# Dense stage of a two-layer graph network: seeded y banks, a joint power for x and x1, and the mean products on another engine

**Profile.** The page is one execution under the profiler, slowest core; times in us unless marked ns, Lnnn a source line. Parts: engine busy times, 40 slices in busy tenths (PEclk is TensorE's granted clock), DMA queues, the critical chain, the costliest instruction groups (busy, mean ns, idle before and its releaser), DMA issues. The chain is left out here.

```text
span 4028.2 us, 66639 instructions
## 1 busy us (share of the span) xinstructions
PE 3225.7 (80%) x14600; PEld 2221.6 (55%) x14600; DVE 3110.5 (77%) x9165; ACT 2355.6 (58%) x6104; POOL 3078.9 (76%) x3513
## 2 busy tenths in 40 slices
PE   4999999999999999999999487777878300177777
PEld 2666666666666666666666366666666200044444
DVE  5888888888888888888888477777777655577776
ACT  2888887887888887878787255555555433211010
POOL 4888888888888888888888366666666377677777
PEclk9999999999999999999999788888888655588888
DMA  3666666666666666666666345555555388777775
GB/s 119 241 239 240 235 237 232 235 242 242 240 240 235 238 241 243 240 227 239 241 235 230 95 156 184 167 184 173 177 174 173 140 282 280 246 253 248 248 243 193
DMA packets 243886, 878.65 MB, mean 218 GB/s; under 512 B 51561, under 2 KB 55499, under 8 KB 218712
## 3 DMA queue, kind: packets, MB, share of 16 engines
q1 hardware_dynamic: 177592, 726.01, 50.4%
q0 software_dynamic: 66208, 151.80, 12.2%
HBM read 312.76 MB, written 568.62 MB: 219 GB/s over the span
## 5 line engine op out<-in xcount | busy, mean ns | idle before, releaser
L789 PE MATMUL ps_y<-w_ya,h0t 128*128 128x256 f32 x3136 | 788.9, 395 | 0.0
L767 PE MATMUL ps_z<-h1t,w 128*128 128x512 f32 x1568 | 705.9, 593 | 0.0
L789 PEld LDWEIGHTS ps_y<-w_ya,h0t 128*128 128x128 f32 x3136 | 568.4, 191 | 152.3 <-issue 89.8
L700 ACT ACTIVATE n<-x,nb,r 128x256 f32<-128x256 f32 x784 | 406.6, 589 | 259.4 <-DVE nb L542 259.3
L554 DVE SCALAR_TENSOR_TENSOR x<-ps_y,ry,nd 128x256 f32<-128x256 f32 x784 | 325.2, 477 | 272.7 <-POOL ry L622 270.3
L654 POOL TENSOR_TENSOR nd<-xg,beta_b 128x512 f32<-128x512 f32 x392 | 490.6, 1273 | 46.3 <-DMA xg<-in_x 46.3
L717 ACT ACTIVATE nd<-xg,nb,r 128x256 f32<-128x256 f32 x784 | 406.8, 590 | 140.5 <-DVE nb L562 140.4
L767 PEld LDWEIGHTS ps_z<-h1t,w 128*128 128x128 f32 x1568 | 283.0, 191 | 281.5 <-issue 281.5
L622 POOL TENSOR_TENSOR r<-ve,neg_half 128x4 f32<-128x4 f32 x392 | 402.6, 1027 | 30.7
L1390 PE MATMUL ps_de<-w_all,ht 128*128 128x256 f32 x784 | 273.6, 525 | 163.7 <-ACT msg L1308 163.7
L1301 ACT ACTIVATE ht<-ps_te 128x512 f32<-128x512 f32 x196 | 106.6, 595 | 401.8 <-PE ps_te L1381 401.8
(11 more groups left out here) (297 smaller groups left out, 7466.5 us busy)
## 6 DMA issues: line engine op xcount, KB each, us to landing
nodes<-nd SPq DMA_DIRECT2D x196, 1024.0 KB, 4.1
xg<-in_x SPq DMA_DIRECT2D x196, 512.0 KB, 6.5
rows<-n SPq DMA_DIRECT2D x196, 512.0 KB, 4.9
out_x<-og SPq DMA_DIRECT2D x196, 512.0 KB, 6.6
partial<-acc SPq DMA_DIRECT2D x49, 544.0 KB
x_slots<-x1e SPq DMA_DIRECT2D x49, 512.0 KB, 2.6
rows<-n1e SPq DMA_DIRECT2D x49, 512.0 KB, 4.6
h1own<-rows SPq DMA_DIRECT2D x49, 512.0 KB, 5.6
```

Of the source, the lines that this page charges most:

```text
L700: last = nc.scalar.activation(n1[c][:, t, 0:D], x1[c][:, t, :], ACT.Relu, bias=nb1[c % 2][:, t:t + 1], scale=r1[c % 2][:, t:t + 1])
L767: last = nc.tensor.matmul(ps_z[m][:], w_12[:, k, m * P:(m + 1) * P], h1t[c % 2][:, k, :, :].rearrange("p t n -> p (t n)"), start=k == 0, s ...
L789: last = nc.tensor.matmul(o, h0t[c % 2][:, h * HT + t, k, :], w_sum[:, k, :], start=False, stop=t == HT - 1 and k == K - 1)
```

**Timings so far.**

| what | before |
|---|---|
| time, median of 3 runs | 4035.53 us (4026.21 to 4038.87) |
| profiled execution, its own time | 4029.92 us |
| its span | 4028.2 us |
| busy in the span: PE, DVE, ACT, POOL | 3225.7, 3110.5, 2355.6, 3078.9 us |
| busy from 500 to 1500 us (dense stage): PE, DVE, ACT, POOL | 976.41, 860.24, 797.82, 873.71 us |
| granted TensorE clock from 500 to 1500 us | 1.00 |
| in that stretch: ACT n1 waits for DVE nb1 | 123.8 us |
| in that stretch: DVE x1 waits for POOL ry | 127.1 us |
| in that stretch: ACT n0 waits for DVE nb0 | 50.9 us |
| in that stretch: POOL adds wait for DVE means and variances | 57.1 us |

**Task.**

```python
h = relu(layernorm(x))
y = h @ W + bias_gat + h @ W_res + b_res      # edges: attention, in later stages
x = x + gamma * (y - mean(y)) * rsqrt(var(y) + 1e-5) + beta
h = relu(layernorm(x))
z = gcn(gcn(h, W1, b1), W2, b2)               # edges again, in later stages
x = x + where(z >= 0, z, prelu_a * z)
```

**Patch.** In the dense stage: (1) the bias product stays for the first group alone; for later groups the bias, now kept in 128 partitions, is copied into the bank as soon as the bank has been read: bank 0 by VectorE between the two halves of x1, bank 1 by ScalarE behind zp. (2) Means and variances of x (group i) and x1 (group i-3) lie in one tile; GpSimd takes one addition and one power on 128 x 8 for both. (3) The products -mean * r are made on GpSimd by two multiplications for both at once; VectorE's two instructions go. (4) GpSimd makes ry for group i-2 ahead of that, at the end of step i, where it made ry for group i-3 at the start of step i.

```diff
...
@@ -491,6 +493,12 @@
             def node_rows(g):
 
                 return group_rows(nodes, g).rearrange("p t (n d) -> p t n d", n=2)
+
+            bias_tiles = byc_b[:].unsqueeze(1).broadcast_to([P, HT, D])
+
+            def bank_tiles(h):
+
+                return ps_y[h][:].rearrange("p (t d) -> p t d", t=HT)
 
             @block.sync
             def _(sp):
@@ -527,6 +535,10 @@
 
             @block.vector
             def _(dve):
+                for b in range(2):
+                    nc.vector.memset(mv[b][:], 1.0).then_inc(mv_zero, 1)
+                dve.wait_ge(mv_zero, 2)
+
                 def step(i, b):
                     if runs(i, 3, G):
                         g, c = i - 3, (b - 3) % U
@@ -535,12 +547,6 @@
                             y = ps_y[h][:].rearrange("p (t d) -> p t d", t=HT)
                             nc.vector.tensor_tensor(y, y, gamma_d[:].unsqueeze(1).broadcast_to([P, HT, D]), ALU.mult
                                                     ).then_inc(yg_ready, 1)
-                    if runs(i, 4, G):
-                        g, c = i - 4, (b - 4) % U
-                        dve.wait_ge(r1_ready, g + 1)
-                        after(dve, n1_ready, g - 1)
-                        nc.vector.scalar_tensor_tensor(nb1[c % 2][:], mv1[c % 2][:, :, 0], -1.0, r1[c % 2][:],
-                                                       ALU.mult, ALU.mult).then_inc(nb1_ready, 1)
                     if runs(i, 3, G):
                         g, c = i - 3, (b - 3) % U
                         dve.wait_ge(ry_ready, g + 1)
@@ -555,12 +561,9 @@
                                                                       ry[c % 2][:, u:u + 1], nd[c][:, u, 1, :],
                                                                       ALU.mult, ALU.add)
                             last.then_inc(x1_half[h], 1)
-                    if runs(i, 1, G):
-                        g, c = i - 1, (b - 1) % U
-                        dve.wait_ge(r0_ready, g + 1)
-                        after(dve, n0_ready, g - 1)
-                        nc.vector.scalar_tensor_tensor(nb0[c % 2][:], mv0[c % 2][:, :, 0], -1.0, r0[c % 2][:],
-                                                       ALU.mult, ALU.mult).then_inc(nb0_ready, 1)
+                            if h == 0:
+                                dve.wait_ge(x1_half[0], g + 1)
+                                nc.vector.tensor_copy(bank_tiles(0), bias_tiles).then_inc(seeded[0], 1)
                     if runs(i, 6, G):
                         g, c = i - 6, (b - 6) % U
                         if not isinstance(g, int) or g >= U:
@@ -587,10 +590,10 @@
                     if runs(i, 3, G):
                         g, c = i - 3, (b - 3) % U
                         dve.wait_ge(x1_stats, (g + 1) * T)
-                        after(dve, nb1_ready, g - 1)
+                        after(dve, nb01_ready, i - 1)
                         nc.vector.memset(held[:, 0:1], 0.0)
                         for t in range(T):
-                            last = nc.vector.bn_aggr(mv1[c % 2][:, t, :], bs1[:, t, :])
+                            last = nc.vector.bn_aggr(mv[b % 2][:, 1, t, :], bs1[:, t, :])
                         last.then_inc(x1_moments, 1)
                     if runs(i, 0, G):
                         dve.wait_ge(x_loaded[b], (b_count(i, b, 0) + 1) * 16)
@@ -598,29 +601,16 @@
                         for t in range(T):
                             nc.vector.bn_stats(bs0[:, t, :], xg[b][:, t, :]).then_inc(x_stats, 1)
                         dve.wait_ge(x_stats, (i + 1) * T)
-                        after(dve, nb0_ready, i - 1)
+                        after(dve, nb01_ready, i - 1)
                         nc.vector.memset(held[:, 1:2], 0.0)
                         for t in range(T):
-                            last = nc.vector.bn_aggr(mv0[b % 2][:, t, :], bs0[:, t, :])
+                            last = nc.vector.bn_aggr(mv[b % 2][:, 0, t, :], bs0[:, t, :])
                         last.then_inc(x_moments, 1)
 
                 stages(dve, G, LAG, step, first=3)
 
             @block.gpsimd
             def _(pool):
-                def ve_count(i, n):
-
-                    if isinstance(i, int):
-                        before = sum(min(max(i - lag, 0), G) for lag in (3, 3, 0))
-                        return before + sum(0 <= i - lag < G for lag in (3, 3, 0)[:n + 1])
-                    return i * 3 - 6 + n + 1
-
-                def inv_sd(to, var, i, n, s, add):
-
-                    nc.gpsimd.tensor_tensor(ve[:, n, :], var, add[:, 0:T], ALU.add).then_inc(ve_ready, 1)
-                    pool.wait_ge(ve_ready, ve_count(i, n))
-                    nc.gpsimd.tensor_tensor(to, ve[:, n, :], neg_half[:, 0:T], ALU.pow).then_inc(s, 1)
-
                 HALF = C // 2 + 1
                 assert HALF + math.ceil(C / 2) <= G + LAG
                 def tag_step(i):
@@ -639,12 +629,6 @@
                                                      ).then_inc(tag_got, 16)
 
                 def step(i, b):
-                    if runs(i, 3, G):
-                        g, c = i - 3, (b - 3) % U
-                        pool.wait_ge(ssq_ready, 2 * g + 2)
-                        after(pool, x1_half[1], g - 1)
-                        after(pool, ry_ready, g)
-                        inv_sd(ry[c % 2][:], ssq[c % 2][:], i, 0, ry_ready, eps_d)
                     if runs(i, 0, G):
                         pool.wait_ge(x_loaded[b], (b_count(i, b, 0) + 1) * 16)
                         after(pool, x1_half[1], i - U + 1)
@@ -664,17 +648,31 @@
                             nc.gpsimd.tensor_scalar(zs[:, m, :, :], zp[c % 2][:, m, :, :], am_col[:, m:m + 1],
                                                     abz_col[:, m:m + 1], ALU.mult, ALU.add).then_inc(zs_ready, 1)
                     tag_step(i)
-                    if runs(i, 3, G):
-                        g, c = i - 3, (b - 3) % U
-                        pool.wait_ge(x1_moments, g + 1)
-                        after(pool, n1_ready, g - 1)
-                        after(pool, r1_ready, g)
-                        inv_sd(r1[c % 2][:], mv1[c % 2][:, :, 1], i, 1, r1_ready, eps)
-                    if runs(i, 0, G):
-                        pool.wait_ge(x_moments, i + 1)
-                        after(pool, n0_ready, i - 1)
-                        after(pool, r0_ready, i)
-                        inv_sd(r0[b % 2][:], mv0[b % 2][:, :, 1], i, 2, r0_ready, eps)
+                    if runs(i, 2, G):
+                        g, c = i - 2, (b - 2) % U
+                        pool.wait_ge(ssq_ready, 2 * g + 2)
+                        after(pool, x1_half[1], g - 1)
+                        after(pool, ry_ready, g)
+                        nc.gpsimd.tensor_tensor(vy[:], ssq[c % 2][:], eps_d[:], ALU.add).then_inc(vy_ready, 1)
+                        pool.wait_ge(vy_ready, g + 1)
+                        nc.gpsimd.tensor_tensor(ry[c % 2][:], vy[:], neg_half[:, 0:T], ALU.pow).then_inc(ry_ready, 1)
+                    if runs(i, 0, G + 3):
+                        q = b % 2
+                        after(pool, x_moments, min(i + 1, G))
+                        after(pool, x1_moments, i - 2)
+                        after(pool, n0_ready, min(i - 1, G))
+                        after(pool, n1_ready, i - 4)
+                        after(pool, r01_ready, i)
+                        nc.gpsimd.tensor_tensor(ve[:], mv[q][:, :, :, 1], eps[:].rearrange("p (n t) -> p n t", n=2), ALU.add
+                                                ).then_inc(ve_ready, 1)
+                        after(pool, nb01_ready, i)
+                        nc.gpsimd.tensor_tensor(negm[:], mv[q][:, :, :, 0], neg_one[:].rearrange("p (n t) -> p n t", n=2), ALU.mult
+                                                ).then_inc(ve_ready, 1)
+                        pool.wait_ge(ve_ready, 2 * i + 2)
+                        nc.gpsimd.tensor_tensor(r01[q][:], ve[:], neg_half[:].rearrange("p (n t) -> p n t", n=2), ALU.pow
+                                                ).then_inc(r01_ready, 1)
+                        pool.wait_ge(r01_ready, i + 1)
+                        nc.gpsimd.tensor_tensor(nb01[q][:], negm[:], r01[q][:], ALU.mult).then_inc(nb01_ready, 1)
 
                 for i in range(G + LAG):
                     step(i, i % U)
@@ -692,13 +690,14 @@
                                                  ps_t[h][:], ACT.Copy).then_inc(h0t_ready, 1)
                     if runs(i, 4, G):
                         g, c = i - 4, (b - 4) % U
-                        act.wait_ge(nb1_ready, g + 1)
+                        act.wait_ge(nb01_ready, g + 4)
+                        q = (b - 1) % 2
                         if not isinstance(g, int) or g >= U:
                             act.wait_ge(rows_stored[c], b_count(i, b, 4) * 16)
                         after(act, t1_ready, 2 * (g - U + 1))
                         for t in range(T):
```

(48 more changed lines are left out.)

**Outcome.** New time over old: 1.0684, so slower.

| what | before | after |
|---|---|---|
| time, median | 4037.2 us (4026.21 to 4039.17, 4 runs) | 4309.77 us (4308.91 to 4315.5, 4 runs) |
| ratio to before | 1 | 1.0684, 95% interval 1.0662 to 1.0706 |
| profiled execution: its own time, its span | 4029.92, 4028.2 us | 4315.5, 4313.8 us |
| busy from 500 to 1500 us: PE, DVE, ACT, POOL | 976.41, 860.24, 797.82, 873.71 us | 832.28, 781.74, 738.75, 763.02 us |
| granted TensorE clock there | 1.00 | 0.95 |

What follows compares the result with a forecast made beforehand. The prediction took a lengthened cycle through ScalarE and GpSimd, from n through ssq to the next n, to bound the dense stage: 0.96 to 1.76 us more for each of 196 groups, giving 4235 us, range 4140 to 4385.

Steps and rivals of the forecast that it cites:

- The cycle before: Dense stage before the change: ScalarE from n to ssq 8.66 us, then VectorE's gamma scaling and nb, 2.1 us to next n.
- The new cycle: Dense stage after: n waits for ssq through GpSimd's ry, power and product; period 11.95 to 12.75 us, 190 to 345 us more.
- The step from ssq to n: GpSimd's serial instructions and hand-overs between ScalarE's squares of y and n: 2.3 us plus the wide power, replacing 2.1.
- The joint power: GpSimd's power of eight elements: 1.03 us if per instruction, about 1.85 by elements; taken as little more than the narrow.
- ScalarE's part: ScalarE's work from n to the sums of squares: stays near 8.6 us, a bias copy added, the wait for y shrinking.
- the forecast 11.95 us: Lower end of the dense stage's predicted period per group, whose upper end was 12.75 us; 0.96 us more per group.
- The seeds: Bias copies into the banks: remove at most 0.77 us of TensorE per group, add about 0.58 us to ScalarE, one to VectorE.
- The way to a faster end: ry's short wait on ssq hides GpSimd's series behind TensorE, giving back 0.6 us per group: 3915 us; chance of faster 0.12.

**Why the prediction was right, and where its sizes were off.**

**The main cause.** The change put GpSimd's series between ScalarE's sums of squares of y (ssq) and the next normalisation n of x1: ry's addition and power, then the joint addition, negation, power and product (joint: on 128 x 8, for x and x1 at once). n waits for that product, ScalarE's round from n ends in the next sums of squares, and so the groups follow each other in one cycle of 11.91 us, where a group took 10.99 us before. With that link alone cut (ry made from the sums of the group before, every instruction kept) the kernel took 3995.6 us in place of 4309.8, less than the 4037.2 of the kernel before. The cause is this order of waits; an instruction's length counts as far as it stands in it.

**The cycle before.** The prediction saw a cycle beside TensorE in the kernel before, from ssq through VectorE's scaling by gamma and nb to n. That reading was not right: VectorE stood only 2.7 us in 1000 before the scaling, so ssq was done by then and released nothing. What closed there ran from x1 to the means of x on VectorE, then through GpSimd's power for x and ry's, to the next x1: 10.87 us, with a wait at each hand-over in nearly every turn.

```profile
1008.72 1.66 DVE L554 SCALAR_TENSOR_TENSOR x<-ps_y,ry,nd 128x256 f32<-128x256 f32 x4 [1.37 <-POOL ry L622]
...
1017.01 0.20 POOL L620 TENSOR_TENSOR ve<-mv,eps 128x4 f32<-128x4 f32 x1 [0.50 <-DVE mv L604]
...
1018.55 1.01 POOL L622 TENSOR_TENSOR ry<-ve,neg_half 128x4 f32<-128x4 f32 x1
...
1019.59 1.66 DVE L554 SCALAR_TENSOR_TENSOR x<-ps_y,ry,nd 128x256 f32<-128x256 f32 x4 [1.41 <-POOL ry L622]
```

So ssq had held nobody up before, and the change made it count. The new cycle that the prediction built on it is the one that the trace after shows.

**The step from ssq to n.** The prediction put the series in place of 2.1 us and priced it at 2.3 us plus the joint power. The trace shows 3.79 us from the last sum (1012.99) to n (1016.78) with a power of 1.64, that is 2.15 us plus the power. This held to 0.15 us.

**The joint power.** The prediction took it as little longer than the narrow power's 1.03 us, with 1.85 as the other bound; it is 1.64 us. This term of the point forecast was too small by 0.6 us. That it lies on the cycle with all its length is shown: with an addition of 0.20 us in its place the kernel took 3950.8 us at a clock of 1.00. The kernel after took 4234.3 us with its clock held at 1.00 (below), which is 1.45 us more for each of the 196 groups; the instruction is 1.44 us longer.

**ScalarE's part.** The prediction kept it near 8.6 us; it is 8.12 (1004.87 to 1012.99), because y, without its bias products, ends before ScalarE is ready for it. These 0.48 us, with the 0.15 us by which the series was shorter, made up for the longer power, so that the forecast 11.95 us for a narrow power nearly equals the 11.91 measured with a wide one: two errors of opposite sign.

**What was left out: the clock.** TensorE waits 2.18 us for n in a turn, and in about a third of the groups its clock then falls to the lower level of 1.2 GHz (granted 0.58 in one such stretch of 3.1 us, behind a wait of 2.18 us at 1.00); the products of y take 4.82 us in place of 3.62, the sums come later, and the group takes 13.1 us. With idle transposes in that wait the granted clock was 1.00 in place of 0.95 and the kernel took 4234.3 us. That is the 4235 of the forecast, reached by luck since its two errors cancel, and the 75 us to the measured 4309.8 are this omission. The Trainium skill (TensorE: Matmul & The Clock Gate, Part 1, What's actually happening) describes the slow clock as the state in which TensorE rests, and the fast one as what activity earns; the filled wait, with its clock of 1.00, agrees with that.

**The seeds.** The forecast counted at most 0.77 us per group of TensorE's time as given back, and expected nothing of it while the cycle rules. Alone the seeds gave 4030.3 us (ratio 0.9988, interval to 0.9997): most of the removed products' time became waiting time, and TensorE's wait for n rose from 21.3 to 81.5 us in 1000 us. VectorE's copy of 0.69 us cost nothing there: its product nb0 took 166 ns in place of 835 in that kernel. With the lengthened cycle, where y's end counts, they saved 77 us: without them the kernel took 4386.4.

**The way to a faster end.** For 3915 us the prediction needed a wait for ssq short enough to hide the series behind TensorE. GpSimd stood about 1.25 us before ry's addition in an undisturbed turn, and TensorE 2.18 us before n, so nothing hid. Even with that wait cut the kernel took 3995.6 us: GpSimd hardly stood still in its turn of 10.68 us, so its own round is the next limit that the trace shows.

**The order alone.** With ry put back behind the joint power the kernel still took 4231.7 us: n is freed, but x1 waits for ry behind the joint series, which waits for the means of x; a turn takes 11.97 us. TensorE's clock fell there as well (granted 0.94), but its work is not on that cycle, and the intervals stayed at 12 us. It is the cycle of the kernel before, made longer: from the means of x to x1 GpSimd's series takes 3.64 us (1018.20 to 1021.84) where it took 2.55 (1017.01 to 1019.56). The wider power is 0.66 us of that, the negation and the product, which VectorE had made before, most of the rest. What the kernel before had, and the joint power gave up, is that the power for x1 ran (1015.48 to 1016.52) while VectorE still did the statistics of x, off the way to ry. Merged, and behind ry, it cannot start before y's sums; put ahead of ry, not before the means of x. For the saving, 1.64 us in place of twice 1.03, GpSimd had no use in the kernel after, where it waits for ssq in every turn. No run keeps the two powers apart with ry ahead of them, so what the merging alone costs is read from the traces and not shown.

**What to carry to other kernels.**

Before two small instructions are merged, ask when the inputs of each are ready: the merged one starts with the later input and ends for the earlier user too, and if one of the users lies on a cycle through the engines, the saving in busy time turns into a longer cycle. Follow that cycle from one start of an instruction to its next start; engine by engine the busy times (all below 84% after the change) show nothing. Mind the order within an engine too: the joint power needed nothing of ssq, but stood behind ry, which waited for it, and cutting that one wait was worth 314 us here, the clock's part included. And when TensorE waits for others, its clock can fall as well; that cost 75 us where its products lay on the cycle, and nothing where they did not.

**What the runs showed of the hardware that was not expected.**

- GpSimd's power to -0.5 is not proportional to the elements: 1.03 us on 128 x 4, 1.64 us on 128 x 8, beside 0.20 us for an addition or a product at either size. By these two sizes it takes, as an estimate, 0.42 us and 0.15 us more for each element of a partition.
- Where TensorE waited 2.18 us for n in a turn of 11.91 us, its clock fell in about a third of the groups, and the stretch from 500 to 1500 us had 0.95. With idle transposes in that wait, which left 0.94 us of it, the same stretch had 1.00. Other kernels of this case had 0.94 with a wait of 2.03 us in a turn of 11.97, 0.98 with 1.85 us in 12.54, and 1.00 with 1.04 us in 10.68.
- The fallen clock lengthened the groups only where TensorE's products lay on the cycle: 13.1 us in place of 11.91 in the kernel after, about 14.1 in place of 12.54 with the bias products put back. With ry put back behind the joint power the clock fell as much, and the groups stayed at 12 us.
- VectorE's product nb0 on 128 x 4 took 835 ns in the mean before, its twin nb1 152 ns. With the seeds alone, where nb0 comes later, behind the copy into the bank, it took 166 ns:

```profile
L572 DVE SCALAR_TENSOR_TENSOR nb<-mv,r 128x4 f32<-128x4 f32 x91 | 15.1, 166 | 0.0
```

  Before, nb0 ran from 1010.29 to 1010.99 us, and GpSimd's addition on 128 x 512 ended at 1010.97. With the seeds alone nb0 ran from 1000.69 to 1000.85 us, and that addition ended at 1000.83. The Trainium skill (GPSIMD Engine Reference, 1. Specifications) names contention on the SBUF interfaces between GpSimd and VectorE's instructions with two inputs in SBUF, as nb0 is. That agrees, but no run here varied it alone.
